# A diffusion-transformer block on one core: opening and first pass in another order, weights split in parts

**Profiler page.** How to read it: one execution, slowest core, us unless ns; L and a number is a source line. 1 busy time by engine, 2 the same in 40 slices (tenths; PEclk the granted TensorE clock), 3 DMA queues, 4 the chain that set the end, 5 groups by cost and what they waited for, 6 DMA issues and landing times.

```text
span 364.3 us, 8197 instructions
## 1 busy us (share of the span) xinstructions
PE 326.2 (90%) x2796; PEld 285.0 (78%) x2796; DVE 275.0 (75%) x771; ACT 203.2 (56%) x330; POOL 71.5 (20%) x156
## 2 busy tenths in 40 slices
PE   0979269946999999999999999999999999899995
PEld 0879055835599969996999699969996999569995
DVE  7696985677778888888888888888888877536433
ACT  1056237234737683778376837793769377563431
POOL 1026010052006200620062006300630062001000
PEclk9999856975899999999999999999999999698999
DMA  6990003000300031003000300030101010100010
GB/s 163 262 342 27 0 4 80 3 1 6 94 1 3 2 100 36 0 2 97 32 0 0 97 32 0 0 97 32 49 0 19 34 49 2 46 6 2 0 50 32
DMA packets 12525, 16.43 MB, mean 45 GB/s; under 512 B 1505, under 2 KB 11205, under 8 KB 12498
## 3 DMA queue, kind: packets, MB, share of 16 engines
q1 hardware_dynamic: 12498, 16.08, 15.5%
HBM read 13.69 MB, written 2.38 MB: 44 GB/s over the span
## 4 chain that ended last, share of the span: by engine, by line
PE 76%; DVE 8%; SPq 5%; issue 5%; DMA 2%; POOL 2%; ACT 0%; DVEq 0%; POOLq 0%
PE psum L272 31%; PE psum L576 16%; PE psum L525 10%; PE psum L512 7%; PE psum L493 5%; PE psum L469 3%; SPq L300 3%; DMA gate<-in_b 2%; PE psum L649 2%; PE psum L539 1%; SPq L292 1%; DVE arena L1157 1%; DVE kT L1094 1%; DVE qk_sum L1039 1%; PE psum L572 1%
## 5 line engine op out<-in xcount | busy, mean ns | idle before, releaser
L853 ACT ACTIVATE arena<-psum 128x1024 f32<-128x1024 f32 x64 | 62.5, 1024 | 16.5 <-PE psum L512 15.8
L405 POOL TENSOR_TENSOR arena<-arena,gain 128x288 f32<-128x288 f32 x16 | 12.1, 757 | 194.6 <-DVE arena L1075 194.6
L878 ACT ACTIVATE arena<-psum 128x512 f32<-128x512 f32 (+1 forms) x40 | 22.2, 554 | 48.3 <-PE psum L272 46.9
L493 PE MATMUL psum<-ident_r,qk_stack 128*128 128x128 f32 x256 | 30.2, 266 | 16.4 <-DVE qk_stack L1086 10.8
L576 PE MATMUL psum<-w_hi,hid_hi 128*128 128x288 f32 x144 | 44.5, 309 | 0.0
L576 PE MATMUL psum<-w_lo,hid_hi 128*128 128x288 f32 x144 | 42.5, 295 | 0.0
L576 PE MATMUL psum<-w_hi,hid_lo 128*128 128x288 f32 x144 | 42.5, 295 | 0.0
L1153 DVE TENSOR_TENSOR hid_lo<-arena,hid_hi 128x512 fp32r<-128x512 f32 (+1 forms) x40 | 25.8, 644 | 21.8 <-ACT hid_hi L878 21.8
L493 PEld LDWEIGHTS psum<-ident_r,qk_stack 128*128 128x128 f32 x256 | 27.4, 151 | 18.7 <-ACT gate_rows L901 7.2
L525 PE MATMUL psum<-arena,v_ext 128*32 128x256 f32 x512 | 37.1, 410 | 0.0
L512 PE MATMUL psum<-qT,kT 55*128 55x256 f32 x256 | 31.6, 349 | 3.6 <-DVE arena L1157 2.5
(11 more groups left out here) (147 smaller groups left out, 807.7 us busy)
## 6 DMA issues: line engine op xcount, KB each, us to landing
x_ln<-in_x SPq DMA_DIRECT2D x8, 288.0 KB, 3.2
arena<-in_x SPq DMA_DIRECT2D x8, 288.0 KB, 3.0
out<-arena SPq DMA_DIRECT2D x7, 288.0 KB, 2.2
arena<-in_w_mod SPq DMA_DIRECT2D x1, 1296.0 KB, 13.0
arena<-in_w SPq DMA_DIRECT2D x1, 1296.0 KB
arena<-in_w SPq DMA_DIRECT2D x1, 1152.0 KB
arena<-gate_scratch SPq DMA_DIRECT2D x8, 144.0 KB, 3.2
gate<-gate_scratch SPq DMA_DIRECT2D x8, 144.0 KB, 3.0
```

The lines of the kernel that those rows point to most:

```text
L405: nc.gpsimd.tensor_tensor(q_gained[:, t, :].rearrange("p (h d) -> p h d", d=HD), qk_norm[:, t, 0:H].rearrange("p (h d) -> p h d", d=HD), g ...
L493: last = nc.tensor.transpose(psum[:, 6 + c, k * P:(k + 1) * P].bitcast(F32R), qk_stack[:, t, c, 2 * u:2 * u + 2, :].rearrange("p h r -> p ...
L853: nc.scalar.activation(prob[:, u % 4, :].rearrange("p (c n) -> p c n", c=2), psum[:, score_bank(u):score_bank(u) + 2, :], ACT.Exp).then_in ...
L878: last = nc.scalar.activation(dst[:, slot, 0:n], psum[:, hidden_bank(m, i), 0:n], ACT.Gelu_apprx_tanh)
```

**Old kernel.**

| what | value |
|---|---|
| median of 3 runs | 365.41 us (363.7 to 366.25) |
| profiled execution, own time | 366.11 us |
| its span | 364.3 us |
| PE busy | 326.2 us (90%) |
| DVE busy | 275.0 us (75%) |
| ACT busy | 203.2 us (56%) |
| GpSimd busy | 71.5 us (20%) |
| chain that ended last, by engine | PE 76%, DVE 8%, DMA issue 5%, issue 5% |

**Reference program.**

```python
# x (8, 256, 288), c (8, 288), 16 heads of 18, MLP 1152, all float32
mod = swish(c) @ w_mod + b_mod                     # w_mod (288, 6*288)
sh_msa, sc_msa, g_msa, sh_mlp, sc_mlp, g_mlp = split(mod, 6, axis=1)
xn = ln(x) * (1 + sc_msa[:, None, :]) + sh_msa[:, None, :]
q, k, v = heads(xn @ w_qkv + b_qkv)                # w_qkv (288, 3*288)
q, k = ln(q) * g_q, ln(k) * g_k                    # over the 18 of a head
o = softmax(q @ k.T * 18 ** -0.5) @ v
x = x + g_msa[:, None, :] * (o @ w_proj + b_proj)
xn2 = ln(x) * (1 + sc_mlp[:, None, :]) + sh_mlp[:, None, :]
x = x + g_mlp[:, None, :] * (gelu(xn2 @ w1 + b1) @ w2 + b2)
```

**Change tried.**

- The raw weights lie in separate places of the arena, so that they can be loaded, rounded and split in parts. w_qkv is loaded, centred, rounded and split in three parts (rows 0 to 127, 128 to 255, tail) ahead of the other weights; the first columns of w_mod are loaded from ACT's queue.
- The constant fills go from DVE to GpSimd.
- Modulation: instead of 60 products that make columns directly, per half, six make rows of eight sequences, ACT copies them out, and small transposes turn them into columns.
- The first QKV product runs term by term over all six output banks, as the parts of the weight become ready.
- q and k of sequence 0 get one Newton chain for both tiles; of sequence 1, chains on DVE in place of GpSimd.
- Pass 0 is written out: w_proj and w1 are split in its gaps, and the second LayerNorm of sequence 0, its modulation and w2's low halves go to pass 1.
- `keep_clock` puts products of the identity in places where PE waits, in the opening, pass 0 and the closing.
- In the closing the gate of y stands ahead of the split of x2, and one group of scores ahead of an MLP tile.

```diff
+            act.dma_start(raw_modv[0][0:KM, :, :], ...).then_inc(s_modraw, 16)
+            for k in range(2):
+                sp.dma_start(raw_qkv[:, k, :], w_qkv[k * P:(k + 1) * P, :]).then_inc(s_qkvraw[k], 16)
+            tail_rows(w_qkv, b_qkv, W_QKV, s_qkvraw[2])
...
@@ TensorE
+            def keep_clock(n, bank):
+                for _ in range(n):
+                    nc.tensor.matmul(psum[:, bank, 0:P], ident[:, :], ident[:, :], start=True, stop=True)
...
+            def qkv_first():
+                def term(cols_of, w, stop=False):
+                    for t in range(TILES):
+                        for c in range(3):
+                            last = nc.tensor.matmul(psum[:, 3 * t + c, 0:H], cols_of(slice(t * P, (t + 1) * P)),
+                                                    w[:, W_QKV + c * H:W_QKV + (c + 1) * H], start=first, stop=stop)
+                        if stop:
+                            last.then_inc(s_qkv, 1)
+                for k in range(2):
+                    first = k == 0
+                    pe.wait_ge(s_xv[0], k + 1)
+                    pe.wait_ge(s_qkvhi, k + 1)
+                    term(lambda tok: xs_hi[0][:, k, tok], w_hi[:, k, :])
+                    first = False
+                    pe.wait_ge(s_qkvlow, k + 1)
+                    term(lambda tok: xs_hi[0][:, k, tok], w_lo[:, k, :])
+                    pe.wait_ge(s_xs[0], k + 1)
+                    term(lambda tok: xs_lo[0][:, k, tok], w_hi[:, k, :])
+                pe.wait_ge(s_fill, 2)
+                pe.wait_ge(s_wqkv, 1)
+                pe.wait_ge(s_xs[0], 3)
+                term(lambda tok: xs_tail[0][:, tok], w_tail, True)
...
+            keep_clock(14, 5)
+            pe.wait_ge(s_silu, 1)
+            pe.wait_ge(s_modraw, 32)
+            mod_rows(0)
+            for j in range(3):
+                ln_transpose(0, 0, j)
+            mod_columns(0)
+            keep_clock(8, 5)
+            qkv_first()
+            pe.wait_ge(s_xv[0], 3)
+            pe.wait_ge(s_modB, 32)
+            mod_rows(1)
+            mod_columns(1)
+            keep_clock(10, 7)
+            pe.wait_ge(s_const, 2)
+            stack_transpose(0, 0)
+            stack_transpose(0, 1)
+            stack_transpose(0, 2)
+            stack_transpose(0, 3)
+            pe.wait_ge(s_qT, 1)
+            pe.wait_ge(s_kT, 1)
+            pe.wait_ge(s_modG, 64)
+            for i in range(2):
+                last = mod_product(psum[0:SEQS, gate_bank + i, 0:H], raw_gate, i)
+            last.then_inc(s_gatemm, 1)
+            pe.wait_ge(s_gate, 1)
...
+            wait_for_scores(0)
+            first_scores(0, False)
...
+            attention(0, False)
+            qkv(1, 1)
+            o_back(0, 0)
+            pe.wait_ge(s_v, TILES + 1)
+            keep_clock(2, 2)
+            o_back(0, 1)
+            keep_clock(2, 2)
+            pe.wait_ge(s_wproj, 1)
+            project(0, 0)
+            project(0, 1)
+            stack_transpose(1, 0)
+            stack_transpose(1, 1)
+            keep_clock(6, 2)
+            stack_transpose(1, 2)
+            stack_transpose(1, 3)
...
             scores(LAST, 4)
+            scores(LAST, 5)
             pe.wait_ge(s_xs[1], 3 * m + 3)
             up_tile(m, 0)
-            scores(LAST, 5)
...
             up_tile(m, 3)
+            keep_clock(4, 0)
             o_back(LAST, 0)
             o_back(LAST, 1)
+            keep_clock(1, 0)
             project(LAST, 0)
@@ VectorE
...
+            dve.wait_ge(s_x, 16)
+            ln_statistics(0, 0, x_ln)
+            ln_variance((0, 0))
+            centre(0)
+            normalise(0, 0, x_ln)
+            centre(1)
+            low_qkv(0)
+            mod_read(0)
+            centre(2)
+            low_qkv(1)
+            split_x(0, 0, 0)
+            split_x(0, 0, 1)
+            dve.wait_ge(s_qkvhi, 3)
+            low_tail(W_QKV).then_inc(s_wqkv, 1)
+            split_x(0, 0, 2)
...
+            first_rsqrt()
+            qk_normalise(0, 0)
+            qk_normalise(0, 1)
...
@@ VectorE, body of pass p, older = p > 1
+                else:
+                    dve.wait_ge(s_x2, TILES)
+                    ln_statistics(1, 0, x2)
+                    ln_variance((1, 0))
...
+                if not older:
+                    low_w2(0)
                 attn_read(p, 0)
...
+                if not older:
+                    low_w2(1)
                 attn_read(p, 1)
...
+                else:
+                    dve.wait_ge(s_zT[0], 9)
+                    normalise(1, 0, x2)
                 attn_read(p, 2)
...
+                else:
+                    low_w2(2)
                 attn_read(p, 3)
+                if not older:
+                    hand_on(0)
+                    round_x2(0)
+                    split_x2(0)
...
@@ VectorE, closing
+            gate_y(m - 1)
+            shift_maxima(LAST)
             round_x2(m)
             split_x2(m)
-            gate_y(m - 1)
-            shift_maxima(LAST)
```

More of the change, by code:

```diff
@@ L108, in dit_block @@
[L108 to L112, removed]
+            start, at = at, at + size
+            return arena[:, start:at].rearrange("p (u n) -> p u n", u=shape[0])
+        raw_qkv = carve(3, 3 * H)
+        raw_gate = carve(3, 2 * H)
+        raw_modv = [carve(3, 2 * H) for _ in range(2)]
+        first_part = at
+        raw_w1 = carve(3, MLP)
@@ new lines, in dit_block @@
+        raw_w2 = carve(FT, H)
+        raw_proj = carve(3, H)
+        assert at == 3 * W_ALL + 3 * NMOD + FT * H
+        raw_of = {W_QKV: raw_qkv, W_PROJ: raw_proj, W_1: raw_w1}
+        at = 0
+        squares = carve(TILES, QK)
+        at = 0
+        prob = carve(4, 4 * SEQ)
+        at = 3 * 3 * H + 3 * 2 * H
+        qk_norm = carve(TILES, QK)
+        q_gained = carve(TILES, H)
+        attn = carve(GROUPS, SEQ)
+        x_res = carve(TILES, H)
+        assert at <= first_part
+        at = first_part
@@ L166, in dit_block, with is_int @@
         LAST = SEQS - 1
+        def is_int(p, value):
+            return isinstance(p, int) and p == value
         def is_last(p):
[L169 removed]
+            return is_int(p, LAST)
         def hidden_slot(m, i):
@@ L194, in score_bank, with ln_place, ln_together, stack_bank @@
             return 4 if u == 1 else 2 if u % 2 == 0 else 0
-        mod_bank = (5, 3)
-        def ln_bank(which, n):
-            return ((4, 2, 5) if is_last(n) else (4, 5, 3)) if which else (6, 7, 4) if isinstance(n, int) and n == 0 else (6, 7, 6)
+        mod_row_bank = (0, 6)
+        mod_col_place = ((7, SEQ), (6, 0))
+        gate_bank = 6
+        def ln_place(which, n, j):
+            if is_int(n, 0):
+                return ((6, 0), (7, 0), (6, SEQ))[j]
+            return (((4, 2, 5) if is_last(n) else (4, 5, 3)) if which else (6, 7, 6))[j], 0
+        def ln_together(n):
+            return is_int(n, 0)
+        def stack_bank(q, n):
+            return (6, 4, 2, 0)[n] if is_int(q, 0) else (0, 0, 3, 0)[n] if is_int(q, 1) else 6
         s_const = sem("constants_made")
@@ L279, in row, with shift_rows, full_tiles @@
                 return v.rearrange("(o n) -> o n", o=1)
+            def shift_rows(p):
+                sp.wait_ge(s_mc, p + 1)
+                for j in range(2):
+                    at_row = HALF * j + SHIFT
+                    sp.dma_start(qT[at_row:at_row + 1, :, :].bitcast(F32),
+                                 shiftT[UNITS * j:UNITS * (j + 1), :]).then_inc(s_md, 16)
+            def full_tiles(w, c, s):
+                sp.dma_start(raw_of[c][:, 0:2, :], w[0:2 * P, :].rearrange("(k p) n -> p k n", p=P)).then_inc(s, 16)
@@ new lines, in tail_rows, with mod_weights @@
+            def tail_rows(w, b, c, s):
+                for r in range(3):
+                    sp.dma_start(raw_of[c][r * TAIL:(r + 1) * TAIL, 2, :], w[2 * P:H, :]).then_inc(s, 16)
+                for r in range(2):
+                    sp.dma_start(raw_of[c][TAIL3 + r:TAIL3 + r + 1, 2, :], row(b)).then_inc(s, 16)
+            def mod_weights(dst, c, n, s):
+                sp.dma_start(dst[0:KM, :, :], w_mod.rearrange("(k p) n -> p k n", p=KM)[:, :, c:c + n]).then_inc(s, 16)
+                sp.dma_start(dst[KM:KM + 1, 2, :], row(b_mod[c:c + n])).then_inc(s, 16)
@@ L285, in _ @@
[L285 to L296, removed]
+            mod_weights(raw_modv[1], 3 * H, 2 * H, s_modB)
@@ L411, in _, with body @@
             ln_power(0, 0)
[L413 to L420, removed]
             pool.wait_ge(s_gain, 1)
+            ln_power(0, 1)
             for t in range(TILES):
                 qk_gain(0, t)
-            ln_power(0, 1)
-            def body(p, further, prev, older):
+            copy_mod(0, 1)
+            ln_power(0, 2)
+            for t in range(TILES):
+                qk_gain(1, t)
+            def body(p, further, older):
                 copy_mod(0, p + 1)
+                if is_int(p, 1):
+                    ln_power(1, 0)
+                    copy_mod(1, 0)
                 qk_gain(p + 1, 0)
```

(219 more changed lines are left out.)

491 lines of the change are left out of this document (214 added, 277 removed).

**Estimate beforehand.** PE bounds the middle; DVE and load order rule the opening. From 365.4 us: opening -17, pass 0 -3, pass 1 +3, closing -1.5 make 346.9, given as 346 us, range 337 to 355.

**After the run.** Change in run time: -4.7%.

The changed kernel takes 346.67 us (median of 4 runs, 346.04 to 349.23), the kernel before 364.56 us beside it: ratio 0.953, 95% interval 0.947 to 0.959. The profiled execution took 347.06 us, its span is 345.3 us. All ratios in this document are to the kernel before as measured beside the run in question, and leave out executions in a slow state (over 1.5% above the fastest of the kernel), which is why 352.84 us can stand as 0.976 and 353.2 us as 0.969.

The account below looks back on a forecast made before the run.

Parts of the forecast that it names:

- The opening: Up to the first scores of sequence 0: DVE and load order rule; scores near 37 us, 17 us earlier.
- give about 1.5 back: Opening, first sum of squares to scores: gate products, now in front of the scores, cost about 1.5 us.
- The joint Newton chain: Opening, between first sum of squares and scores: one chain for both tiles saves about 2.5 us.
- DVE is inside the low half of w2, 6.16 us: Opening before the change: this DVE work delays the first sum of squares to 38.59 us.
- Pass 0: Loses the second LayerNorm and GpSimd's Newton chain, takes on pieces of w_proj and w1: 3 us saved of 35.8.
- pass 1: Receives that LayerNorm and the 6.16 us of w2, so DVE becomes its limit: 3 us lost.
- Passes 2 to 6: The steady passes in the middle of the kernel stay as they are.
- The closing: Gate of y goes ahead of the split, and identity products keep the clock: 1.5 us saved.
- the identity products keep the clock: Closing: identity products hold the clock; part of the 1.5 us saved there, with no size of its own.
- The strongest way to the other side: Fixed ACT and DVE order: one late load holds the opening, gaining only 6 us; pass 1 pays 9: 368 us.
- The clock as a rival for the whole gain: Experiments' rival: without identity products the opening's QKV product runs at 1.2 GHz, kernel loses 6 us or more; no chance given.

**Why the prediction was right, and where its terms were off.**

The time was right: 346 us was forecast (337 to 355), 346.67 measured, and faster by over 1% with a chance of 0.93. The main cause of the outcome is the opening, whose first scores come 14.1 us earlier (53.93 to 39.86), out of 19.0 us by the traces. Two things in it were priced by a run each on the changed kernel. With 1.3 MB more loaded ahead of w_qkv, so that its centring began where it did before the change (13.25 against 13.45 us), the first scores came 6.5 us later (46.39) and the kernel took 353.2 us. With the first QKV product held until all parts were split, they came 5.0 us later (44.84) and it took 352.84 us. Both at once was not run, so the two need not add up. What remains of the 14.1 us was not isolated; the traces show w_qkv's rounding, which before the change waited behind that of w_proj until 21.84 us, the moving of the w1 and w2 splits, and the joint Newton chain.

That the forecast came within 1 us is luck in part. Against the traces the opening gained 2.9 us less than forecast and pass 1 lost 1.8 more, while pass 0 gained 1.2 more and the closing 4.0 more, and these cancel. Of the closing's 4.0 us, nearly all is a clock that was low in the profiled execution of the kernel before.

- The opening, forecast 17 us. The part up to the QKV product held: its end was estimated at 21.5 us and came at 20.9, and the first sum of squares, estimated near 23, came at 21.19. The mis-sized term is what stood for the gate products, "give about 1.5 back". They run in front of the scores with their copy and the issue behind it, from 34.28 to 39.86, 5.6 us where 0.8 us stood before the change. With them moved ahead of the transposes the scores came 4.4 us earlier and the kernel took 342.13 us. Where they stood before, PE waited for the sums of squares anyway. The joint Newton chain, forecast to save 2.5, is in the 1.5 us by which the stretch from the first sum of squares to the end of the transposes got shorter (14.6 to 13.1).
- "DVE is inside the low half of w2, 6.16 us": the row was read as DVE's own work. GpSimd was splitting w1 at the same time, and DVE stood until that ended. In the kernel before, with only w2's subtraction left out, the first scores came 2.2 us earlier, and the next DVE operation, of 2x288 elements, took 3.77 in place of 0.44 us. In the changed kernel, where GpSimd splits no weights beside it, w2's low half takes 3.1 us in three pieces.
- Pass 0, forecast 3 us saved, measured 4.2; pass 1, forecast 3 us lost, measured 4.8. The mechanism held: in pass 0 PE's waits fell from 8.7 to 4.8 us, though its clock also rose (0.74 to 0.89), and the forecast had no term for that. DVE's work in pass 1 rose from 30.0 to 37.0 us, and PE, full before (37.32 of 37.32 us), was busy 38.41 of 42.14 and waited for DVE in the rest. Part of pass 1's loss belongs to pass 0, since at its start PE waits 1.97 us for k, whose last reads stand behind a piece of w1. Together the two passes came out at 0.6 us lost where none was forecast, so the weight splits and the LayerNorm moved there were nearly paid for by what else changed in these passes; their own price was not measured.
- Passes 2 to 6, forecast unchanged: 182.50 and 182.48 us.
- The closing, forecast 1.5 us, measured 5.5. The wait in front of the scores shrank from 1.51 to 0.43 us, with the gate of y ahead of the split and a group of scores ahead of an MLP tile. What was missed is the clock: in the profiled execution of the kernel before it was down for some 7 us after that wait and for some 4 us more at the projections (0.91 over the closing, 1.00 after the change). In another execution of the same closing it did not fall, and the closing took 50.5 us in place of 54.8: against that one the change saves 1.3 us. With the closing's order alone put back in the changed kernel, the closing took 2.8 us longer. The forecast's "the identity products keep the clock" did not hold here: without all of them the closing took 49.16 us against 49.22.
- The strongest way to the other side, one late load that holds the fixed order, did not occur, but it is at work when a load does come late: 1.3 MB more ahead of w_qkv cost 6.5 us.

The clock as a rival for the whole gain falls: without any identity product the kernel took 350.9 us, so that most of the gain stays. Between two executions with the same opening and pass 0 these two stages differed by 3.2 us, against 3.6 us without the identity products; whether the identity products are worth anything is left open.

**What to carry to other kernels.**

In an opening that is bound by weights, sort loads, rounding, splitting and products by the first result that needs them, and start the product on the parts that are ready; here an early load was worth some 6.5 us and the start by parts 5.0, while the two passes that took the displaced splits together lost 0.6 us. Look also at what stands ahead of the first needed weight in the order of each engine: here a rounding of w_proj, which had to wait for its load. Small side products belong in a wait of PE, never between the last producer and the next long stage: the same 3 us of gate products held the scores 4.4 us longer in the one place than in the other. Before a long DVE row is priced as work, look at GpSimd's rows over the same time, and at the time of a like operation elsewhere.

**What the runs showed of the hardware.**

- A subtraction on DVE with both inputs in SBUF did not proceed while GpSimd ran one of its own: 2x288 elements took 3.77 in place of 0.44 us and ended 0.3 us after GpSimd's, which ran over 128x2304 elements.
- After the same wait of 1.51 us, behind the same work, TensorE's granted clock stayed at 2.4 GHz in one execution, fell to 1.2 GHz for some 3 us in another and for some 7 us in a third, where it fell again later for some 4 us; the closing took 50.5, 52.0 and 54.8 us. Behind a wait of 0.42 or 0.43 us in its place it did not fall in five executions. A single profile can misprice such a closing by 4 us.
- With 1.3 MB more ahead of it in the queue, w_qkv's first part could be centred only 5.5 us later (13.25 against 7.79), and only in the later case did DVE wait for the load, so the load itself came later by at least that.
